# Feed-forward stage in two passes through DRAM, each product as seven block products, in a gated-attention layer on eight cores

## The chip, the cores and the metric

The kernel runs on the eight cores of one Trainium2 chip, four on each of two dies. Every core runs the same program on one of the eight sequences, with a full copy of the weights; the cores exchange nothing. The metric is the device time in microseconds (us) of the slowest core.

## The reference, cut to what matters

x has shape (8, 4096, 1024), all in float32. One layer is gated attention over groups of 256 tokens plus a linear part over the whole sequence, then a feed-forward stage; each is followed by a layer norm without gain.

```python
normed = layernorm(x) * norm_g + norm_b
hv = silu(normed @ W_h + b_h);  v, gate = hv[..., :2048], hv[..., 2048:]
qk = silu(normed @ W_qk + b_qk)                  # 128 wide; four scaled copies: quad_q, lin_q, quad_k, lin_k
attn = relu(quad_q @ quad_k.T / 256 + bias) ** 2 # in groups of 256 tokens
out = gate * (attn @ v + lin_q @ (lin_k.T @ v / 4096))
x = layernorm(x + (out @ W_o + b_o + x))
h = relu(x @ W1 + b1)                            # W1: 1024 x 4096
x = layernorm(x + h @ W2 + b2)                   # W2: 4096 x 1024
```

## The kernel before, in words

It is written directly in engine instructions: one program each for SP (DMA issue), GpSimd, TensorE, ScalarE and VectorE (emit_sync, emit_gpsimd, emit_tensor, emit_scalar, emit_vector). Each engine runs its list in the order written, and waits on semaphores by hand: wt(engine, name, value) holds that engine, and all that stands behind in its list, until the counter is reached. SP's and GpSimd's DMA issues are such instructions too. All matmuls are bf16 with float32 sums in PSUM, which has eight banks of 128x512 (pb0 to pb7).

**First stage** (128 units u): x is loaded, normed, transposed into nfm, which stays in SBUF, and v and qk are made (L490, L471); v goes to DRAM (v_sp), the scaled qk too (hd_sp). The sum lin_k.T @ v gathers in four banks (L500). At u = 119 SP loads hring (L277) and the first vb (L282). GpSimd's list holds the norm chain, the heads, and the casting loads of wv, wg and wo.

**Attention**, eight blocks b of 512 tokens. For each of 16 pieces e of 128 features: gate_mm (eight matmuls, L552), gate_silu on ScalarE, quad_mm (five matmuls, L568 and L574), product on VectorE. Then for four tiles of 128 tokens: wo_mm (two halves of 16 matmuls, L586), pre2 (adds xr, L827), statistics, x2_bf16, transposes (L599), x2_evict to xfmst (L709), x2_f32 (L715). SP stores x2 (x2_sp) and its transpose (xfm_sp). x_plus (L819) stands in VectorE's list among the products, after e = 8 to 11, and waits for the load of xr. TensorE's quad_mm waits for the product two pieces before. GpSimd adds b2 to x2 (L443) ahead of its store, and issues the loads of the later stage: one of eight pieces of w1 at the start of blocks 1 to 7 (L428; the last at L437), and in blocks 0 to 3 two of eight pieces of w2 (L432), cast from float32 to bf16 on the way, into a DRAM copy w2_sp. As SBUF comes free at the end of block 7, SP loads xfm and the parts w2a, w2b, w2c.

**Feed-forward**, eight blocks of 512 tokens. Up: 32 groups of eight matmuls (L638), each followed by a Relu on ScalarE (L741) that leaves h1 in SBUF. Down: for four tiles and two halves 32 matmuls (L661), VectorE adds xr (L870), statistics, norm (L876), store. w1 and w2 both stay in SBUF.

Of the kernel before, what the change touches and what calls it, by code (L numbers as in the profile page):

```python
# [7 lines left out]
F32 = mybir.dt.float32  # L8
# [12 lines left out]
NT = 32  # L21
# [45 lines left out]

def build_program():
# [17 lines left out]
    w1_h = din("w1", [8, 128, 4096])  # L86
    w2_h = din("w2", [2, 128, 16384])
# [8 lines left out]
    w2_sp = dtmp("w2_sp", [2, 128, 16384], BF16)  # L96
# [37 lines left out]
    hst = at("hst", o + 82944, 2 * 1536, BF16)
# [3 lines left out]
    vb = at("vb", o + 32768, 4 * 2048, BF16)  # L138
    hring = at("hring", o + 49152, 2 * 1536, BF16)
    bo = at("bos", o + 56320, 1024, F32)  # L140
    b2 = at("b2s", o + 60416, 1024, F32)
    x2bf = at("x2bf", o + 64512, 2 * 1024, BF16)
    xfmst = at("xfmst", o + 68608, 2 * 1024, BF16)
    linkv = at("linkv", o + 72704, 2048, BF16)
    gate = at("gate", o + 76800, 3 * 512, F32)
    sims = at("sims", o + 82944, 512, F32)
    attnT = at("attnT", o + 84992, 2 * 1024, BF16)

    w2b = at("w2b", o, 8192, BF16)
    w2c = at("w2c", o + 32768, 8192, BF16)  # L150
    xfm = at("xfm", o + 72704, 2 * 4096, BF16)

    pb = []
    for i in range(8):
        if i == 6:
            pb.append(nc.alloc_psum_tensor("pb6", [128, 1024], BF16))
        else:
            pb.append(nc.alloc_psum_tensor(f"pb{i}", [128, 512], F32))
    pT = pb[6]
# [5 lines left out]
    def sems(name, n):  # L165
# [64 lines left out]
    def emit_sync(sy):  # L230
# [70 lines left out]
        sy.dma_start(out=b2[:], in_=bass.AP(b2_h.tensor, 0, [[0, 128], [1, 1024]])).then_inc(d_b2, 16)  # L301
# [665 lines left out]
```

## Time and profile before

| | us |
|---|---|
| runs (slowest core of each) | 1868.9, 1869.16, 1908.08; median 1869.16 |
| profiled execution: span of its slowest core (core 4) | 1874.3 |
| spans of its eight cores | 1816.8 to 1874.3 |
| TensorE matmul busy (core 4) | 1732.2 (92%) |
| VectorE, ScalarE, GpSimd busy | 549.0, 467.2, 272.5 |

The profile is of one execution, and its span runs from the first to the last instruction of a core; no other time of that execution is recorded, so sums are made against the span. PE is TensorE's matmuls, PEld its weight loads, DVE VectorE, ACT ScalarE, POOL GpSimd, SP the engine that issues most DMAs. Matmul durations overlap, so that a matmul of 0.38 us can follow the one before it after 0.22. PEclk is the granted TensorE clock as a share of 2.4 GHz. "idle before, releaser" is the time that an engine stood still ahead of an instruction, and what ended it.

### The profile page before, as it was taken

Reading aid. Unit: us, or ns where it says so; the run is one execution under the profiler, and the core shown is the slowest. Engines: PE = TensorE matmul, PEld = TensorE weight load, DVE = VectorE, ACT = ScalarE, POOL = GpSimd, SP = SyncE. Lnnn points to the kernel's source line nnn. Section 1 sums busy time; section 2 is a strip of 40 time slices with the busy share of each in tenths; the row PEclk is TensorE's granted clock in tenths of the full one; section 3 lists DMA queues with packets and bytes.
Section 4 is the critical chain, followed back from the end, with each engine's and each line's share of the span. In section 5 each row is a group of like instructions: output and inputs, shape, how many; then the busy total and the mean of one; then the engine's idle time right before and its main releaser. Section 6 shows DMA issues by size and latency. Waiting matters only on the chain.

```text
span 1874.3 us, 24212 instructions; the slowest of 8 cores (1816.8 to 1874.3 us)
## 1 busy us (share of the span) xinstructions
PE 1732.2 (92%) x8441; PEld 823.0 (44%) x8576; DVE 549.0 (29%) x947; ACT 467.2 (25%) x715; POOL 272.5 (15%) x416
## 2 busy tenths in 40 slices
PE   1799899799788799999998999999999999999998
PEld 0344444355344345445543444444444444444443
DVE  1556454343424254444430110202011020201102
ACT  0344344223131222322323022130312203031120
POOL 2424222003021130230230000101000010100001
PEclk9899999899798899999999999999999999999999
DMA  9457761845564734434474110200111010110201
GB/s 185 125 147 181 160 167 76 163 118 120 131 120 130 146 116 129 134 116 126 128 232 128 46 68 34 79 23 34 57 46 68 24 65 33 48 57 12 79 1 45
DMA packets 49557, 182.53 MB, mean 97 GB/s; under 512 B 5408, under 2 KB 9504, under 8 KB 44320
## 3 DMA queue, kind: packets, MB, share of 16 engines
q1 hardware_dynamic: 45552, 151.35, 23.8%
q0 software_dynamic: 3888, 29.62, 11.8%
q8 instruction: 74, 1.21, 0.3%
q14 instruction: 43, 0.35, 0.1%
HBM read 148.71 MB, written 70.25 MB: 117 GB/s over the span
## 4 chain that ended last, share of the span: by engine, by line
PE 80%; DMA 13%; DVE 2%; issue 2%; POOL 1%; ACT 1%; SPq 0%; DVEq 0%; POOLq 0%; ACTq 0%
PE pb L661 23%; PE pb L638 23%; PE pb L586 11%; PE pb L490 9%; PE pb L552 7%; DMA xr<-x 6%; DMA xt<-x 3%; PE pb L574 2%; DMA xfm_sp<-xfmst 1%; DMA hring<-hd_sp 1%; PE pb L500 1%; DMA v_sp<-vst 1%; PE pb L568 1%; PE pb L471 1%; DVE bnst L208 1%
## 5 line engine op out<-in xcount | busy, mean ns | idle before, releaser
L638 PE MATMUL pb<-xfm,w1s 128*128 128x512 bf16 x2048 | 445.1, 380 | 9.5 <-ACT h L741 9.5
L741 ACT ACTIVATE h<-pb,prms 128x512 bf16<-128x512 f32 x256 | 175.8, 687 | 651.0 <-PE pb L638 651.0
L638 PEld LDWEIGHTS pb<-xfm,w1s 128*128 128x128 bf16 x2048 | 200.5, 98 | 252.1 <-issue 12.1
L870 DVE TENSOR_TENSOR xr<-pb,xr 128x512 f32<-128x512 f32 x64 | 44.3, 692 | 727.1 <-PE pb L661 727.1
L490 PE MATMUL pb<-wvs,nfm 128*128 128x512 bf16 x999 | 248.8, 390 | 7.0 <-DVE vtmp L803 5.5
L552 PE MATMUL pb<-nfm,wgs 128*128 128x512 bf16 x994 | 244.5, 388 | 1.9 <-DVE gated L811 0.2
L661 PE MATMUL pb<-w2a,h 128*128 128x512 bf16 x1000 | 228.9, 379 | 1.3
L586 PE MATMUL pb<-wos,gated 128*128 128x512 bf16 x1000 | 223.8, 379 | 1.3
L218 POOL TENSOR_SCALAR veps<-mv 128x1 f32<-128x1 f32 x96 | 21.7, 227 | 1318.3 <-DVE mv L213 1316.9
L490 PEld LDWEIGHTS pb<-wvs,nfm 128*128 128x128 bf16 x1024 | 101.0, 100 | 125.2 <-issue 22.5
L661 PEld LDWEIGHTS pb<-w2a,h 128*128 128x128 bf16 x1024 | 100.2, 98 | 120.8
L586 PEld LDWEIGHTS pb<-wos,gated 128*128 128x128 bf16 x1024 | 99.8, 98 | 114.0
L699 ACT ACTIVATE gate<-pb,prms 128x512 f32<-128x512 f32 x128 | 87.9, 687 | 246.0 <-PE pb L552 196.6
L552 PEld LDWEIGHTS pb<-nfm,wgs 128*128 128x128 bf16 x1024 | 101.9, 100 | 100.9 <-issue 8.1
L811 DVE TENSOR_TENSOR gated<-pb,gate 128x512 bf16<-128x512 f32 x128 | 88.2, 691 | 161.9 <-ACT gate L699 82.1
L689 ACT ACTIVATE vst<-vtmp 128x512 bf16<-128x512 f32 x128 | 80.2, 630 | 199.1 <-DVE vtmp L803 177.8
L803 DVE TENSOR_TENSOR vtmp<-pb,bvs 128x512 f32<-128x512 f32 x128 | 88.4, 691 | 130.9 <-PE pb L490 123.6
L661 PE MATMUL pb<-w2c,h 128*128 128x512 bf16 x504 | 120.5, 379 | 0.4
L661 PE MATMUL pb<-w2b,h 128*128 128x512 bf16 x496 | 120.1, 379 | 0.8
L443 POOL TENSOR_TENSOR xr<-xr,b2s 128x1024 f32<-128x1024 f32 x32 | 75.4, 2355 | 84.4 <-ACT xr L715 84.4
L715 ACT ACTIVATE xr<-xr,nmr,rstd 128x1024 f32<-128x1024 f32 x32 | 39.7, 1240 | 172.4 <-DVE x2bf L835 172.4
L574 PE MATMUL pb<-attnT,vb 128*128 128x256 bf16 x512 | 79.8, 280 | 0.7 <-issue 0.6
(57 smaller groups left out, 1000.9 us busy)
## 6 DMA issues: line engine op xcount, KB each, us to landing
xt<-x SPq DMA_DIRECT2D x32, 512.0 KB, 5.7
v_sp<-vst SPq DMA_DIRECT2D x32, 512.0 KB, 7.3
vb<-v_sp SPq DMA_DIRECT2D x32, 512.0 KB, 6.3
xr<-x SPq DMA_DIRECT2D x32, 512.0 KB, 15.1
x_sp<-xr SPq DMA_DIRECT2D x32, 512.0 KB, 2.7
xr<-x_sp SPq DMA_DIRECT2D x32, 512.0 KB, 6.9
out<-xr SPq DMA_DIRECT2D x32, 512.0 KB, 2.6
w_sp<-w POOLq DMA_DIRECT2D x8, 1024.0 KB, 26.1
```

The costliest lines, as they stand in the source:

```text
L443: gp.tensor_tensor(xr[:, i * 1024:(i + 1) * 1024], xr[:, i * 1024:(i + 1) * 1024], b2[:], ALU.add).then_inc(S["s_x2b"], 1)
L490: mm = te.matmul(pb[4 + u % 2][:], nfm_tok(t, c), wv[:, s * 4096 + c * 512:s * 4096 + (c + 1) * 512], start=(c == 0), stop=(c == 7))
L552: mm = te.matmul(pb[4 + n % 2][:], wg[:, w_:w_ + 128], nfm[:, o_:o_ + 512], start=(c == 0), stop=(c == 7))
L574: mm = te.matmul(ps[:, g * 256:(g + 1) * 256], vb[:, v_:v_ + 128], attnT[:, a_:a_ + 256], start=False, stop=(j == 1), skip_group_check=True)
L586: mm = te.matmul(pb[2 + h][:], gated[:, k * 512 + i * 128:k * 512 + (i + 1) * 128], wo[:, h * 8192 + k * 512:h * 8192 + (k + 1) * 512], st ...
L638: mm = te.matmul(pb[4 + n % 2][:], w1[:, w_:w_ + 128], bass.AP(xfm, x_, [[8192, 128], [1024, 4], [1, 128]]), start=(c == 0), stop=(c == 7))
L661: mm = te.matmul(ps[:], h1[:, ci * 512 + i * 128:ci * 512 + (i + 1) * 128], w_, start=(ci == 0), stop=(ci == 31))
L689: sc.activation(vst[:, o_:o_ + 512], vtmp[:, (u % 3) * 512:(u % 3 + 1) * 512], AF.Silu).then_inc(S["s_vsi"], 1)
L699: sc.activation(gate[:, (n % 3) * 512:(n % 3 + 1) * 512], pb[4 + n % 2][:], AF.Silu, bias=prm[:, P_BG + e:P_BG + e + 1]).then_inc(S["s_gsi ...
L741: sc.activation(h1[:, ci * 512:(ci + 1) * 512], pb[4 + n % 2][:], AF.Relu, bias=prm[:, P_B1 + ci:P_B1 + ci + 1]).then_inc(S["s_h1"], 1)
L803: ve.tensor_tensor(vtmp[:, (u % 3) * 512:(u % 3 + 1) * 512], pb[4 + u % 2][:], bv[:, s * 512:(s + 1) * 512], ALU.add).then_inc(S["s_vad"], 1)
L811: ve.tensor_tensor(gated[:, e * 512:(e + 1) * 512], pb[n % 2][:], gate[:, (n % 3) * 512:(n % 3 + 1) * 512], ALU.mult).then_inc(S["s_gat"], 1)
```

## The change

The feed-forward stage becomes two passes over all tokens. The up pass makes h1 for all 4096 tokens and stores it in DRAM (h1_sp); the down pass reads it back. In each pass a product of matrices is cut into 2x2 blocks and made from seven block products (Strassen) in place of eight.

*Up pass.* 64 groups n = 16 B + i: B is one of four pairs of token blocks (1024 tokens), i one of 16 feature pairs (128 f and 128 (f + 16)), in the order GORD. A group is seven products of four matmuls (128x512 each) into five banks. The seven operand matrices of the tokens (2 loaded, 5 formed by VectorE's x_sum, each in two halves of 128x1024 bf16) are made once per B. The seven of the weights stand in w1s, 16 pieces of 3584 columns that stay for the pass: two by ScalarE casts (w1_casts), five by GpSimd (w1_sums), from raw float32 pieces of 1 MB that SP loads into two pairs of buffers. Six of the 16 pieces are made in the attention blocks 3 to 7 and the rest during the first groups. After the products ScalarE copies two banks out, VectorE forms six sums, ScalarE makes four Relu into h1st; SP stores that every second group.

*Down pass.* w2s, 16 pieces made in the last 16 groups in the same way (w2_casts, w2_sums), takes the room of w1s. 16 pairs p of token tiles: seven products of 16 matmuls each into three banks (two sets of three in turn), from hp (2 MB, loaded per pair, three buffers) and four sums hs by VectorE (h_sum, 128x2048 bf16). VectorE adds each bank to yr (the x2 tile, to which GpSimd has added b2) while some banks gather on (add_down); then statistics, norm and store as before. GpSimd no longer adds b2 in the attention blocks, issues no loads there, and w2_sp is gone.

*Memory.* xt, n0, vb, wo, ident and the small tensors move to other addresses; the transposes use bank 6 as before.

```diff
+GORD = [3, 4, 5, 6, 7, 8, 0, 1, 2, 9, 10, 11, 12, 13, 14, 15]
+UP_OPS = ((2,"c",True), (4,"e",True), (1,"b",True), (3,"d",True), (0,"a",True), (5,"c",False), (6,"d",False))
+BANK = {"c": 0, "e": 1, "b": 2, "d": 3, "a": 4}
+DN_OPS = ((0,"a",True), (4,"d",True), (5,"a",False), (1,"c",True), (6,"a",False), (2,"d",False), (3,"a",False))
 # SP
+        def load_w1(i):
...
+            if i >= 2 and i not in (6, 7):
+                wt(sy, "s_w1p", 5 * (i - 1))
+                wt(sy, "s_w1c", 2 * (i - 1))
+            sy.dma_start(out=dst[:], in_=w1_h[GORD[i], :, :]).then_inc(d_w1[i % 2], 16)
+        def load_xop(B):
...
+            if B == 1:
+                for i in range(4):
+                    wt(sy, d_x2o[i], 16 * NB)
...
         for b in range(NB):
             if b:
                 for t in range(4 * b, 4 * b + 4):
                     load_xr(t)
+            if b == 2:
+                load_w1(0)
+                load_w1(1)
             wt(sy, "s_q", 16 * b + 16)
...
+                load_xop(0)
+                load_w1(6)
             for t in range(4 * b, 4 * b + 4):
                 store_x2(t)
                 store_xfm(t)
+                if t == 4 * b + 1 and 4 <= b < 7:
+                    load_w1(b - 2)
+                if t == 4 * b and b == 7:
+                    load_w1(5)
+        for n in range(64):
+            B, i = divmod(n, 16)
+            if i == 0 and B < 3:
+                load_xop(B + 1)
+            if B == 0 and i < 9:
+                load_w1(7 + i)
+            if n == 47:
+                load_w2(0)
+                load_w2(1)
+                wt(sy, "s_up", 7 * 48)
...
+                sy.dma_start(out=hp[0][:], in_=h1_sp[0, :, :]).then_inc(d_hp[0], 16)
+            if B == 3 and 1 <= i < 15:
+                load_w2(i + 1)
+            if n % 2:
+                store_h1(n // 2)
...
+        wt(sy, "s_up", 7 * 64)
+        wt(sy, "s_h1", 4 * 64)
+        load_yr(0, 0)
+        for k in range(2):
+            wt(sy, d_h1[k], 16 * 16)
+        load_yr(0, 1)
+        sy.dma_start(out=b2[:], in_=bass.AP(b2_h.tensor, 0, [[0, 128], [1, 1024]])).then_inc(d_b2, 16)
...
 # GpSimd: w1_sums(0..2) after blocks 3 to 5, (3) and (4) after block 6, the rest after block 7
+            gp.tensor_tensor(w[:, 2 * 512:3 * 512], b12, b22, ALU.subtract).then_inc(S["s_w1p"], 1)
+            gp.tensor_tensor(w[:, 3 * 512:4 * 512], b21, b11, ALU.subtract).then_inc(S["s_w1p"], 1)
+            gp.tensor_tensor(w[:, 0:512], b11, b22, ALU.add).then_inc(S["s_w1p"], 1)
+            gp.tensor_tensor(w[:, 5 * 512:6 * 512], b11, b12, ALU.add).then_inc(S["s_w1p"], 1)
+            gp.tensor_tensor(w[:, 6 * 512:7 * 512], b21, b22, ALU.add).then_inc(S["s_w1p"], 1)
 # TensorE
+            for j, (op, bank, new) in enumerate(UP_OPS):
...
+                if op == 3:
+                    wt(te, "s_sum", 6 * (n - 1) + 5)
+                if op == 0:
+                    wt(te, "s_cpy", 2 * (n - 1) + 1)
+                if op == 5:
+                    wt(te, "s_sum", 6 * n + 1)
+                if op == 6:
+                    wt(te, "s_sum", 6 * n + 2)
+                ps = pb[(5 * n + BANK[bank] + 7) % 8]
+                for c in range(4):
+                    mm = te.matmul(ps[:], w[:, op * 512 + c * 128:op * 512 + (c + 1) * 128],
+                                   bass.AP(X, op * 2048 + c * 128, [[14336, 128], [512, 4], [1, 128]]),
+                                   start=(new and c == 0), stop=(c == 3), skip_group_check=True)
 # ScalarE, group n
+            copy_out(n)
+            relu_out(n, 0)
+            relu_out(n, 1)
+            if n == 0:
+                x2_f32(NT - 1)
+                x2_evict(NT - 1)
+                w1_casts(5)
+            relu_out(n, 2)
+            relu_out(n, 3)
+            if 1 <= n < 11:
+                w1_casts(5 + n)
+            if B == 3:
+                w2_casts(i)
 # VectorE, last attention block and group n
+                if b == NB - 1:
+                    for j in ((), (0, 1, 2), (3, 4, 5, 6), (7, 8, 9))[i]:
+                        x_sum(0, j)
                 pre2(t, 0)
...
+            sums(n)
+            if B < 3 and 5 <= i < 15:
+                if B == 0 and i == 11:
+                    wt(ve, "s_w1p", 80)
+                    wt(ve, "s_w1c", 32)
+                x_sum(B + 1, i - 5)
 # VectorE, pair p
+            for j in range(7):
...
+                add_down(p, j)
+                if j == 0 and p:
+                    norm3(p - 1, 1)
+                if 1 <= j < 5 and p + 1 < 16:
+                    h_sum(p + 1, j - 1)
+                if j == 5:
+                    stats3(p, 0)
+                if j == 6:
+                    if p < 15:
+                        norm3(p, 0)
+                    stats3(p, 1)
```

## Rows read from the trace of the kernel before

**Rows 1.** The cores: span and mean granted clock of two of the eight.

```profile
core 0: 1816.8 us, clock 0.986
core 4: 1874.3 us, clock 0.976
```

**Rows 2.** The page's chain that ended last, share of the span by engine.

```profile
PE 80%; DMA 13%; DVE 2%; issue 2%; POOL 1%; ACT 1%; SPq 0%; DVEq 0%; POOLq 0%; ACTq 0%
```

**Rows 3.** A feed-forward block: us; PE, PEld, DVE, ACT, POOL busy; PEclk; DMA share, GB/s.

```profile
1203.66:1314.17 110.51, 110.19 (x507) 50.10 (x512) 14.77 (x24) 21.98 (x32) 6.34 (x12) 1.00 0.13 48
```

**Rows 4.** Stretches: attention blocks 1 to 4, columns as in rows 3.

```profile
446.00:533.33 87.33, 73.25 (x367) 36.27 (x373) 32.48 (x48) 19.92 (x25) 15.42 (x21) 0.88 0.58 126
533.33:618.49 85.16, 72.42 (x367) 36.22 (x373) 32.48 (x48) 19.88 (x25) 15.51 (x20) 0.92 0.57 129
618.49:700.37 81.88, 70.23 (x366) 35.32 (x372) 32.48 (x48) 19.79 (x25) 15.50 (x20) 0.94 0.59 134
700.37:770.30 69.93, 67.71 (x366) 34.85 (x372) 32.64 (x48) 19.80 (x24) 14.19 (x18) 1.00 0.41 127
```

**Rows 5.** Waits of VectorE and TensorE: total us, times, longest.

```profile
DVE xr L819 <- DMA xr<-x: 52.4, 6, 13.3
PE pb L568 <- DVE gated L811: 33.5, 7, 9.6
```

**Rows 6.** DMA issues: queue, count, KB each, median us to landing.

```profile
w_sp<-w POOLq DMA_DIRECT2D x8, 1024.0 KB, 26.1
v_sp<-vst SPq DMA_DIRECT2D x32, 512.0 KB, 7.3
xfm<-xfm_sp SPq DMA_DIRECT2D x8, 1024.0 KB, 5.3
b2s<-b SPq DMA_DIRECT2D x1, 512.0 KB, 11.9
```

**Rows 7.** Time line of TensorE at the end of the first stage: start, us.

```profile
356.43 0.58 PE L512 MATMUL pb<-hring 128*128 128x256 bf16 x2 [11.24 <-DMA hring<-hd_sp]
356.81 3.14 PE L490 MATMUL pb<-wvs,nfm 128*128 128x512 bf16 x8
```

**Rows 8.** Time line at the start of feed-forward, ScalarE and TensorE.

```profile
989.81 1.01 ACT L709 COPY xfmst<-pb 128x1024 bf16<-128x1024 bf16 x1 [9.79 <-DMA xfm_sp<-xfmst]
991.55 8.79 PE L638 MATMUL pb<-xfm,w1s 128*128 128x512 bf16 x34 [9.55 <-ACT h L741]
```

**Rows 9.** DMA, 940 to 995 us, and two stretches, columns as in rows 3.

```profile
DMA packets 2092, 13.45 MB, mean 245 GB/s; under 512 B 226, under 2 KB 226, under 8 KB 996
958.00:966.00 8.00, 7.95 (x44) 3.86 (x44) 4.05 (x8) 2.25 (x2) 3.89 (x5) 1.00 0.85 166
974.00:982.00 8.00, 8.00 (x43) 3.53 (x41) 0.81 (x1) 3.54 (x5) 2.73 (x4) 1.00 0.97 365
```

**Rows 10.** Instructions by line and form: count, busy us, mean ns, idle before.

```profile
L741 ACT ACTIVATE h<-pb,prms 128x512 bf16<-128x512 f32 x256 | 175.8, 687 | 651.0 <-PE pb L638 651.0
L689 ACT ACTIVATE vst<-vtmp 128x512 bf16<-128x512 f32 x128 | 80.2, 630 | 199.1 <-DVE vtmp L803 177.8 <-DMA v_sp<-vst 21.1
L405 POOL TENSOR_SCALAR hst<-qkf,gs,bs 128x512 bf16<-128x512 f32 x16 | 12.1, 767 | 0.0
L819 DVE SCALAR_TENSOR_TENSOR xr<-xr,bos 128x1024 f32<-128x1024 f32 x32 | 38.9, 1217 | 52.4 <-DMA xr<-x 52.4
```

**Rows 11.** Time line of GpSimd and VectorE in the last attention block.

```profile
955.53 2.35 POOL L443 TENSOR_TENSOR xr<-xr,b2s 128x1024 f32<-128x1024 f32 x1 [2.26 <-ACT xr L715]
956.09 0.69 DVE L827 TENSOR_TENSOR xr<-pb,xr 128x512 f32<-128x512 f32 x1 [2.04 <-PE pb L586]
```

**Rows 12.** Time line: hand-over from VectorE to ScalarE, and two Relu in a row.

```profile
960.59 0.80 DVE L835 TENSOR_SCALAR x2bf<-xr,mv,rstd 128x1024 bf16<-128x1024 f32 x1
961.49 1.24 ACT L715 ACTIVATE xr<-xr,nmr,rstd 128x1024 f32<-128x1024 f32 x1 [3.98 <-DVE x2bf L835]
990.72 1.27 ACT L741 ACTIVATE h<-pb,prms 128x512 bf16<-128x512 f32 x2
```

More of the change, by code:

```diff
@@ L139, in build_program @@
[L139 to L150, printed above, removed]
@@ L151, in build_program @@
-    xfm = at("xfm", o + 72704, 2 * 4096, BF16)
+    hring = at("hring", o + 32768, 2 * 1536, BF16)
+    bo = at("bos", o + 39936, 1024, F32)
+    x2bf = at("x2bf", o + 48128, 2 * 1024, BF16)
+    xfmst = at("xfmst", o + 52224, 2 * 1024, BF16)
+    linkv = at("linkv", o + 56320, 2048, BF16)
+    gate = at("gate", o + 60416, 3 * 512, F32)
+    sims = at("sims", o + 66560, 512, F32)
+    attnT = at("attnT", o + 68608, 2 * 1024, BF16)
+    slot_of = [f * 7168 for f in range(9)] + [114688 + i * 7168 for i in range(4)] + [o + i * 7168 for i in range(3)]
@@ new lines, in emit_gpsimd, with add_b2 @@
+        for k in range(16):
+            w2_sums(k)
+        def add_b2(p):
+            for r in range(2):
+                k = 2 * p + r
+                i = k % 4
+                gp.wait_ge(d_x2r[i], 16 * (k // 4 + 1))
+                if k == 0:
+                    gp.wait_ge(d_b2, 16)
+                gp.tensor_tensor(yr[i][:], yr[i][:], b2[:], ALU.add).then_inc(S["s_yb"], 1)
+        add_b2(0)
+        add_b2(1)
+        for p in range(16):
+            rs_chain(gp, 2 * NT + 2 * p)
+            rs_chain(gp, 2 * NT + 2 * p + 1)
+            if p + 2 < 16:
+                add_b2(p + 2)
@@ L666, in emit_scalar @@
+        for p in range(16):
+            down_pair(p)
     def emit_scalar(sc):
@@ L732, in emit_scalar, with copy_out @@
                     x2_evict(4 * b + i - 1)
[L734 to L742 removed]
+        def copy_out(n):
+            for k, bank in ((0, "e"), (1, "b")):
+                wt(sc, "s_up", 7 * n + 2 + k)
+                wt(sc, "s_sum", 6 * (n - 1) + 4 - k)
+                sc.copy(cps[k][:], pb[(5 * n + BANK[bank] + 7) % 8][:]).then_inc(S["s_cpy"], 1)
@@ new lines, in stats3, with norm3 @@
+        def stats3(p, r):
+            wt(ve, "s_add", 7 * p + 6 + r)
+            bn_stats(ve, yr[(2 * p + r) % 4], 2 * NT + 2 * p + r)
+        def norm3(p, r):
+            k = (2 * NT + 2 * p + r) % 8
+            y = yr[(2 * p + r) % 4]
+            wt(ve, "s_rs", 2 * NT + 2 * p + r + 1)
+            ve.tensor_scalar(y[:], y[:], mv[:, 2 * k:2 * k + 1], rstd[:, k:k + 1],
+                             ALU.subtract, ALU.mult).then_inc(S["s_no3"], 1)
+        for j in range(4):
+            h_sum(0, j)
@@ new lines, in emit_vector @@
+        for p in range(16):
+            for j in range(7):
+                if j == 6 and p == 15:
+                    norm3(p, 0)
[8 more added lines that the diff above has]
+                    if p < 15:
+                        norm3(p, 0)
+                    stats3(p, 1)
```

490 lines of the change are left out of this document (334 added, 156 removed).

## The prediction

> **What bounds the kernel now.** I read the spans of the cores first, then the page's chain, the stretches, the waits and the time lines of the places where TensorE stands still. All cores run one program, yet core 0 is 57.5 us shorter than core 4, the slowest [rows 1]; so something besides arithmetic sets the end. TensorE is 80% of the chain and transfers are 13% [rows 2]. The two kinds of time lie apart. A feed-forward block takes 110.51 us at full clock with VectorE busy for 14.8, ScalarE for 22.0 and GpSimd for 6.3 of it [rows 3]: 512 matmuls at 110.51/512 = 0.2158 us, with nothing else to be had. The attention blocks show the other kind: three of them need 87.3, 85.2 and 81.9 us, a later one 69.9 for the same work, and in the three the granted clock falls to 0.88 to 0.94 [rows 4]. The waits say why: VectorE stood 52.4 us before x_plus (L819) for the load of xr, and with it TensorE 33.5 us at L568 [rows 5]. GpSimd had just put two w2 casts on the DMA engines, each landing 26.1 us after issue [rows 6].
>
> **The change, part by part.** Terms are for the profiled execution (1874.3 us); the median of the runs, 1869.16, is 5.1 lower, and I subtract that at the end.
>
> *Fewer matmuls.* Up: 64 groups of 28 = 1792, where 2048 stood; down: 16 pairs of 112 = 1792 for 2048. Same shapes and one LDWEIGHTS each as before, and waits that are already met cost nothing in the 0.2158 [rows 3]. -512 x 0.2158 = **-110.5**. A group is then 6.04 us, a pair 24.2 us.
>
> *The w2 copy in DRAM goes, and with it the DMA queue in front of xr.* Blocks 1 to 3 together lose (87.33 + 85.16 + 81.88) - 3 x 69.93 = 44.6 us against block 4, which still had its w1 load and no w2 [rows 4]. The first two w2 casts also stand ahead of the hring load: TensorE idle 11.24, then eight matmuls in 3.14 where 8 x 0.2158 is 1.73, that is near the 1.2 GHz level [rows 7]; 12 us. In their place SP loads six raw w1 pieces of 1 MB, the first two behind the xr loads on the same queue. I take all, **-56.5**; the ends are 0 and -57.
>
> *The stall at the start of feed-forward goes.* x2_evict waited 9.79 us for its store of xfmst, TensorE 9.55 for h, and then 34 matmuls took 8.79 us instead of 7.34 [rows 8]. There xfm and both halves of w2 were loaded beside the stores, 13.45 MB in all [rows 9]. Now 2 MB of operands and two 1 MB pieces take their place; what is late next is the operand load itself. **-11**, ends 0 and -11.
>
> *Operand sums in the last attention block.* Ten x_sum of 128x1024 stand before pre2 of its last three tiles, and wait for 2 MB issued when the last quad product is done. At 365 GB/s and at 166 [rows 9] that is 6 to 13 us of transfer; VectorE gets there 9 us after. No row has an all-bf16 two-input sum: the bounds are 0.6 us (half of 1.22, two elements at a time) and 1.22 (L819) [rows 10]; I take 0.9. Four of them, two pre2 (L827, 0.69 each [rows 11]) and the statistics just fill a tile's 6.9 us of matmuls, so a late load comes through once: **+3** (0 to +7).
>
> *The product group as a loop.* Per group ScalarE does two copies and four Relu, VectorE six sums from PSUM (0.69 each, as L827 [rows 11]), GpSimd nothing or the weights. Without casts the loop that comes back on itself runs: copy e, copy b (0.69 each, L741), then four further sums on VectorE, the last sum, Relu (0.63, L689) [rows 10], with hand-overs of about 0.1: VectorE's x2bf ended at 961.39, ScalarE began at 961.49 [rows 12]. Two Relu back to back took 1.27 together [rows 12], so one follows 0.6 after the one before it; VectorE's I take alike. Then 0.6 + 0.7 + 0.1 + 4 x 0.6 + 0.7 + 0.1 + 0.6 = 5.2 us, under 6.04: TensorE sets the pace. With two weight casts (0.6 each) behind the last Relu it is 6.4: +0.36 a group. This holds for ten groups of the first sixteen (n = 1 to 10) and for the last sixteen. The first group also has x2_f32 (1.24) and x2_evict (1.01) [rows 8, 12] between its Relu: **+2** (1 to 4).
>
> *Weight feed, first sixteen groups.* w1_sums is five two-input GpSimd operations on 512 elements. No row has that size: 1024 elements take 2.35 (L443) [rows 11], a one-input operation on 512 takes 0.77 (L405) [rows 10]. So the bounds are 0.77 and 2.35; I take 1.3, half of L443 and a little of fixed cost, since it is the same operation. Five make 6.5 us, about the loop's 6.4. The piece after next may be loaded only when this one is summed and cast; 1 MB lands in 5.3 us (xfm) [rows 6], 7 behind an h1 store. (6.5 + 7)/2 = 6.75 is then the pace of a double buffer, and ScalarE stands in w1_casts when it is missed, with the copies and Relu behind it, VectorE's sums behind those, and TensorE last. Sums run some ten us ahead of need, but VectorE's x_sum after group 11 waits for the last of them with only 2 us to spare. 9 pieces x 0.7, 2 for the first of them, which queues behind 2 MB of operands for the next block, 2 for that x_sum: **+10** (3.5 to 52, from 10 x 0.36 and from 9 x (5 x 2.35 - 6.04)).
>
> *Weight feed, last sixteen groups.* w2_sums is a copy (0.77), four sums and two waits on itself: 6.3 us. In 97 us 14 pieces, 8 MB of h1 and 2 MB of the first hp move, 25 MB or 260 GB/s, where the busiest stretch of the old kernel moved 245 with its DMA engines full [rows 9]. Pace 6.6 instead of 6.04, 16 x 0.56 = 9, and the last w2_sums ends some 3 us after TensorE wants it: **+12** (5.6, from 16 x 0.36, to 75, from 16 x (0.77 + 4 x 2.35 + 0.4 - 6.04) + 3).
>
> *Start of the down pass.* The first add_down needs yr plus b2. SP issues yr only after the last Relu, waits until the last h1 store (1 MB) has landed, and issues yr and b2 behind it. The 512 KB v_sp store lands in 7.3, b2 in 11.9 behind four loads, xfm in 5.3 [rows 6]. 2.4 + 6 + 6 + one add_b2 of 2.4 + 0.7 = 17.5 us after the up pass, while products 0 and 4 keep TensorE for only 6.9; the third product waits, about 10 us, and half-clock matmuls follow. **+12** (4 to 18). From pair 1 on VectorE needs per pair seven adds (4.8), four h_sum (at most 2.4 each, twice L819), two statistics and two norms (5), under 20 of 24.2; a sum that TensorE waits for has 3.45 us of another product in front of it. Tail as before: 0.
>
> Sum: -110.5 - 56.5 - 11 + 3 + 2 + 10 + 12 + 12 = -139, that is 1735.3 for a profile and **1730 us** for the median.
>
> A rule on the first feed term. GpSimd's add at 955.53 kept its 2.35 us while VectorE's sum from PSUM ran inside it [rows 11]. The Trainium skill, "SBUF — State Buffer", section "SBUF: two separate sides", says that VectorE and GpSimd share one pair of ports, held for a whole instruction, when VectorE reads two inputs from SBUF. By it the six PSUM sums disturb nothing, with which 2.35 agrees; x_sum would hold w1_sums up. Six x_sum before the last w1_sums, at 0.9, would make the 10 us about 15. No run here shows that pair of operations.
>
> **The rivals.**
> *The DMA engines bound both feeds.* For it: 245 GB/s with the engines full, 166 in one stretch [rows 9]. Against: 365 in another, in the same crowd of loads. At 166 GB/s the last sixteen groups' 25 MB take 152 us (+55 instead of +12), the first sixteen's 20 MB 120 (+23 instead of +10): 1730 + 56 = 1786.
> *The attention stalls stay*, because other transfers collide with xr. For it: even block 4 keeps the DMA engines busy for 0.41 of the time, and the raw pieces come on SP's own queue. Against: with one w1 load in it block 4 lost nothing, and its clock was full [rows 4]. 1730 + 56 = 1786.
> *The loop is longer than 6.04 in all groups*, by hand-overs of 0.25 instead of 0.1 and no overlap at the ends: 6.7 in 38 groups, 7.1 in the rest, about +40: 1770. This is also the case in which the saving in matmuls is given back as waits.
> *Slower: GpSimd is held out while VectorE works.* VectorE is busy 4.2 of 6.04 us, so 1.3 would become 1.3/0.31 = 4.2. Each 0.1 us on the operation lengthens the feed by 9 x 0.5 + 15 x 0.4 = 10.5 us; at the 1024-element price of 2.35 the result is 1840, from 2.6 us on it is no better than before, at 4.2 it is 2030. Against it stand the 2.35 with a VectorE sum inside [rows 11].
>
> **How the numbers follow.** Forecast 0.55 (own range 1705 to 1760), DMA bound 0.17, long loop 0.12, attention stalls stay 0.08, GpSimd at the 1024 price 0.05, held out 0.03. About 2% (37 us) is what a measurement of this kernel can tell from no change. Faster holds the first four cases, 0.92; within 2% the fifth, 0.05; slower 0.03. Low end: with every cost at its small end the sum is -164, that is 1705, and 5 less for the difference between profile and median, which need not be the same: 1700. High end: the DMA case with half of the long loop's 40: 1806.
>
> **What would show it.** Right: no idle time of TensorE over 3 us between 330 and 940 us and blocks 1 to 3 at 70; groups 17 to 47 of the up pass at 6.04 us, the cast groups at 6.4 to 6.8 with ScalarE as the releaser; w1_sums operations at 1.3 us; one idle of TensorE of some 10 us at the third product of the down pass, released by VectorE; pairs at 24.2. Wrong: GpSimd operations over 2 us, ScalarE waiting for w2in in most of the last sixteen groups, or xr loads that still land after 30 us.

## The result and the profile after

The median is 1720.36 us (four runs, 1719.6 to 1763.0) beside 1870.51 for the kernel before on the same chip: ratio 0.920, 95% interval 0.9185 to 0.9218. That is faster by 8%, 10 us below the forecast of 1730 and inside its own range. The profiled execution took 1720.22, its longest span is 1718.7. In some of the later runs the four cores of one die had a lower granted clock; there I compare the slowest of cores 0 to 3, which for the changed kernel is 1716.0 to 1718.7. The later runs were made on three chips, and the changed kernel ran again on only one of them (the section on the losses that are left), so a few us between the others and this result decide nothing.

Two of the eight cores, the answer to [rows 1]:

```profile
core 0: 1703.8 us, clock 0.993
core 1: 1718.7 us, clock 0.985
```

The chain that ended last by engine, the answer to [rows 2]:

```profile
PE 81%; DMA 7%; DVE 4%; issue 3%; POOL 3%; ACT 2%; SPq 0%; DVEq 0%; POOLq 0%; ACTq 0%
```

The cores now lie 15 us apart where they lay 57.5, and transfers are 7% of the chain where they were 13. Stretches of core 1 (columns of [rows 3]): attention blocks 1 and 2, then the first sixteen groups, groups 16 to 47, the last sixteen, pair 0 of the down pass, and pairs 1 to 15.

```profile
427.50:497.10 69.60, 68.36 (x375) 34.98 (x372) 32.65 (x48) 20.02 (x25) 4.43 (x12) 1.00 0.31 112
497.10:566.70 69.60, 68.36 (x374) 35.11 (x374) 32.64 (x48) 20.06 (x25) 4.43 (x12) 1.00 0.39 142
...
909.65:1018.40 108.75, 100.44 (x459) 43.78 (x457) 71.75 (x110) 73.23 (x119) 70.50 (x58) 0.98 0.56 189
1018.40:1211.79 193.39, 193.39 (x898) 87.69 (x897) 135.79 (x213) 126.27 (x192) 0.00 (x0) 1.00 0.32 113
1211.79:1310.92 99.13, 98.90 (x449) 42.80 (x448) 59.14 (x97) 74.00 (x126) 80.61 (x75) 1.00 0.79 270
1310.92:1347.09 36.17, 27.64 (x113) 11.62 (x112) 21.20 (x19) 2.36 (x4) 17.69 (x10) 0.91 0.59 218
1347.09:1709.70 362.61, 362.61 (x1681) 164.31 (x1679) 223.70 (x281) 0.00 (x0) 115.29 (x118) 1.00 0.48 160
```

The blocks of [rows 4] that took 82 to 87 us take 69.6. Groups 16 to 47 and pairs 1 to 15 are solid matmul at full clock: 193.39/896 = 0.2158 us, the price of before, and 362.61/15 = 24.17 us a pair. What is left over lies in three places: the first sixteen groups (108.75 us where 16 groups at 6.04 are 96.7), the last sixteen (99.13, with 74.00 of ScalarE and 80.61 of GpSimd in it), and the seam between the passes (pair 0 takes 36.17). The xr loads of block 1, median us to landing:

```profile
xr<-x SPq DMA_DIRECT2D x4, 512.0 KB, 6.2
```

and the line of x_plus (L1057), whose idle time before it is 0.0 where VectorE had waited 52.4 [rows 5]:

```profile
L1057 DVE SCALAR_TENSOR_TENSOR xr<-xr,bos 128x1024 f32<-128x1024 f32 x32 | 38.9, 1215 | 0.0
```

Time lines of GpSimd and TensorE where the weight feed is late (L538 is the first of w1_sums, L799 the up product, L1122 the first sum of banks):

```profile
934.68 1.26 POOL L538 TENSOR_TENSOR w1s<-w1jb 128x512 bf16<-128x512 f32 x1 [8.06 <-DMA w1jb<-w]
...
937.24 13.81 PE L799 MATMUL pb<-xop,w1s 128*128 128x512 bf16 x56 [2.69 <-DVE sm L1122]
```

and at the seam (L837 down product, L567 last of w2_sums, L579 the add of b2, L1168 h_sum, L1179 add_down):

```profile
1319.64 0.59 PE L837 MATMUL pb<-w2s,hp 128*128 128x512 bf16 x1 [5.32 <-POOL w2s L567]
1320.02 4.91 PE L837 MATMUL pb<-w2s,hs 128*128 128x512 bf16 x16
1328.14 5.30 PE L837 MATMUL pb<-w2s,hs 128*128 128x512 bf16 x16 [3.21 <-DVE yr L1179]
...
1317.44 1.95 POOL L567 TENSOR_TENSOR w2s<-w2ib,w2s 128x512 bf16<-128x512 f32 x1
1324.87 4.64 POOL L579 TENSOR_TENSOR yr<-yr,b2s 128x1024 f32<-128x1024 f32 x2 [5.47 <-DMA b2s<-b]
...
1318.30 2.17 DVE L1168 TENSOR_TENSOR hs<-hp,hs 128x2048 bf16<-128x2048 bf16 x1
...
1330.22 1.22 DVE L1168 TENSOR_TENSOR hs<-hp 128x2048 bf16<-128x2048 bf16 x1
```

The waits are those of the forecast, 8.5 us of them, with matmuls behind them that ran in part at the 1.2 GHz level (16 in 4.91 us, where 3.45 is full). New is that GpSimd's adds take 1.95 for the usual 1.16 to 1.27, and VectorE's h_sum 2.17 for 1.22, as long as the two overlap.

### The profile page after: what moved, and what is told of

It reads as the page before. It is cut to its first block, busy times and chain, and to the rows that moved or that the text cites. A ratio compares the mean times of both kernels' runs of the same rounds, so it can differ in the third digit from the quotient of the medians.

```text
span 1718.7 us, 26148 instructions; the slowest of 8 cores (1703.8 to 1718.7 us)
## 1 busy us (share of the span) xinstructions
PE 1622.6 (94%) x8064; PEld 768.3 (45%) x8064; DVE 949.8 (55%) x1483; ACT 569.6 (33%) x907; POOL 459.1 (27%) x560
## 4 chain that ended last, share of the span: by engine, by line
PE 81%; DMA 7%; DVE 4%; issue 3%; POOL 3%; ACT 2%; SPq 0%; DVEq 0%; POOLq 0%; ACTq 0%
PE pb L837 22%; PE pb L799 14%; PE pb L726 12%; PE pb L630 12%; PE pb L692 11%; DMA xt<-x 3%; PE pb L714 3%; PE pb L708 2%; PE pb L640 1%; DMA w1jb<-w 1%; PE pb L611 1%; DVE bnst L224 1%; PE pb L739 1%; DVE bnst L225 1%; PE pb L600 1%
## 5 line engine op out<-in xcount | busy, mean ns | idle before, releaser
L799 PE MATMUL pb<-xop,w1s 128*128 128x512 bf16 x1792 | 392.6, 380 | 8.5 <-DVE sm L1122 8.5
L799 PEld LDWEIGHTS pb<-xop,w1s 128*128 128x128 bf16 x1792 | 173.7, 98 | 226.5 <-issue 22.9
L837 PE MATMUL pb<-w2s,hs 128*128 128x512 bf16 x1024 | 229.4, 382 | 3.2 <-DVE yr L1179 3.2
L958 ACT ACTIVATE h1st<-sm,prms 128x512 bf16<-128x512 f32 x256 | 175.2, 716 | 107.5 <-DVE sm L1134 74.7
L234 POOL TENSOR_SCALAR veps<-mv 128x1 f32<-128x1 f32 x96 | 22.6, 235 | 663.2 <-DVE mv L229 661.8
L837 PE MATMUL pb<-w2s,hp 128*128 128x512 bf16 x768 | 171.5, 379 | 5.3 <-POOL w2s L567 5.3
L837 PEld LDWEIGHTS pb<-w2s,hs 128*128 128x128 bf16 x1024 | 100.9, 99 | 126.5 <-issue 7.7
L1179 DVE TENSOR_TENSOR yr<-pb,yr 128x512 f32<-128x512 f32 x112 | 77.4, 691 | 143.9 <-PE pb L837 135.1
L579 POOL TENSOR_TENSOR yr<-yr,b2s 128x1024 f32<-128x1024 f32 x32 | 85.2, 2667 | 153.3 <-DMA yr<-x_sp 147.7
L837 PEld LDWEIGHTS pb<-w2s,hp 128*128 128x128 bf16 x768 | 75.2, 98 | 96.3 <-issue 5.8
L1122 DVE TENSOR_TENSOR sm<-pb,cpe 128x512 f32<-128x512 f32 x64 | 44.2, 691 | 112.5 <-PE pb L799 86.6
```

The source lines that it names most:

```text
L579: gp.tensor_tensor(yr[i][:], yr[i][:], b2[:], ALU.add).then_inc(S["s_yb"], 1)
L799: mm = te.matmul(ps[:], w[:, op * 512 + c * 128:op * 512 + (c + 1) * 128], bass.AP(X, op * 2048 + c * 128, [[14336, 128], [512, 4], [1, 12 ...
L837: mm = te.matmul(ps[:], lhs, w2s[k][:, op * 512:(op + 1) * 512], start=(new and k == 0), stop=(k == 15), skip_group_check=True)
L958: sc.activation(dst, src, AF.Relu, bias=prm[:, col:col + 1]).then_inc(S["s_h1"], 1)
L1179: ve.tensor_tensor(y[:, h * 512:(h + 1) * 512], pb[banks[bank]][:], y[:, h * 512:(h + 1) * 512], ALU.add).then_inc(S["s_add"], 1)
```

## Experiments

### What stood in front of xr

Four kernels. The first puts the eight w2 copies back into the changed kernel:

```diff
         for b in range(NB):
+            if b:
+                wt(gp, "s_g", 16 * b)
+            if b < 4:
+                for k in (2 * b, 2 * b + 1):
...
+                    gp.dma_start(out=w2_sp[h, :, j * 4096:(j + 1) * 4096], in_=...).then_inc(d_w2p, 16)
             for t in range(4 * b, 4 * b + 4):
                 rs_chain(gp, NT + t)
```

> The changed kernel (1720.4 us) with the eight casting copies of w2 put back where the kernel before had them: GpSimd issues two of eight 2 MB pieces at the start of attention blocks 0 to 3, float32 to bf16, DRAM to DRAM. Nobody reads the copy; only the transfers are tested. My theory (these copies stood in front of hring and xr on the DMA engines): what the three blocks and the start of attention lost comes back, 44.6 + 12 = 56.6 us, that is 1765 to 1780 us, blocks 1 to 3 at 82 to 88 us instead of 69.6, xr landing after 25 us or more. Rival (the blocks lost their time to the add of b2 on GpSimd or to the w1 casts, which are gone as well): 1720 to 1730 us and xr landings under 10 us.

Measured: 1762.8 in all, but 1721.3 for the slowest of cores 0 to 3 (1721 to 1727 in most runs), 3 to 9 more than the changed kernel. The copies alone cost the blocks nothing (the second row of the table below): my theory, in this form, fell. A plain copy (w2_sp in float32) came beside it:

> As the run before, but the eight copies stay float32: no cast, and 16 MB written instead of 8, from the same queue at the same places. If the bytes on the DMA engines are the cost, it is at least that of the casting copy: +55 to +75 us, 1775 to 1795. If the cast is the cost (many 2-byte elements), the plain copy is cheaper though it moves a third more: under +25 us, below 1745.

1803.9, or 1749.1 on cores 0 to 3 (1760 and 1772 in the other two runs): the bytes count, not the cast; without the cast it is dearer by 28 or more. So I put the w1 cast back as well, which stood ahead of the copies in blocks 1 to 3:

```diff
+                if b in (1, 2, 3):
+                    gp.dma_start(out=w1_sp[b - 1, :, :], in_=...).then_inc(d_w2p, 16)
```

> The changed kernel with all that GpSimd loaded in attention blocks 0 to 3 of the kernel before: the two casting w2 copies a block, now with the old address pattern (rows 64 KB apart), and in blocks 1 to 3 the 2 MB w1 cast ahead of them, here into DRAM where nobody reads it. After the run with the w2 copies alone my theory is a threshold: a block loses what xr lands later than about 21 us after issue. There xr landed after 16 to 19 us and the blocks lost nothing on the undisturbed die (+7 in all, from the wait for hring). With 6 MB instead of 4 MB in front, xr lands after 25 to 35 us: 3 x (5 to 14) + 7 to 12, that is 1740 to 1772 us, and the xr landing less 21 is what each block lost. Rival (the w1 cast does not matter, as block 4 of the kernel before had one and lost nothing): within 5 us of the run with the copies alone, xr under 20 us.

1792.2, or 1756.4 on cores 0 to 3 in the profiled execution (1746 to 1791 in seven of the other eight), with the loss in attention again. Waits of VectorE and TensorE on core 3 between 340 and 700 us:

```profile
DVE xr L1071 <- DMA xr<-x: 28.9, 3, 11.0
...
PE pb L722 <- DVE gated L1063: 18.4, 4, 7.4
```

and the landing of its casts and of xr between 400 and 520 us:

```profile
w_sp<-w POOLq DMA_DIRECT2D x6, 1024.0 KB, 22.8
xr<-x SPq DMA_DIRECT2D x7, 512.0 KB, 30.1
```

Core by core, the landing of xr tells the loss. Attention runs from the first gate product to the first up product; the last column adds up what three landings exceed 21 us by.

| kernel, core | xr landing, blocks 1, 2, 3 (us) | attention | more than 556.6 | over 21 |
|---|---|---|---|---|
| changed, 0 | 6.3, 6.2, 5.9 | 556.6 | 0 | 0 |
| w2 copies, 2 | 17.4, 20.5, 17.9 | 556.6 | 0 | 0 |
| copies and w1 cast, 1 | 22.0, 21.7, 22.3 | 556.5 | 0 | 3.0 |
| copies and w1 cast, 3 | 29.7, 30.3, 25.6 | 580.4 | 23.8 | 22.6 |
| before, 0 | 25.3, 26.1, 26.2 | 574.6 | 18.0 | 14.6 |
| before, 4 | 36.6, 34.6, 33.4 | 602.9 | 46.3 | 41.6 |
| before without the copies (next run), 4 | 14.3, 13.0, 12.7 | 558.9 | 2.3 | 0 |

The loss begins where xr lands 21 to 22 us after issue. Counted as bytes read and written, the two casting copies of a block (6 MB) stay about under that; the plain copies (8 MB) and the copies with the w1 cast (9 MB) go past it. On all eight cores of these kernels the last two columns agree to within 5 us, except on cores 4 to 7 of the plain copies, which lost 6 to 11 us more. That what is lost beyond the last column goes with the lower clock behind such stalls [rows 4] is likely, but wasn't measured apart.

The run with the w1 cast changed a second thing: its copies read w2 in rows 64 KB apart, as in the kernel before, where the run with the copies alone read without gaps. Block 0, which has no w1 cast, tells the two apart: its second copy landed after 17.2 to 23.6 us with the wide rows and after 17.2 to 24.0 without them, so the rows don't matter.

Late xr explains half of the 57.5 us between the cores [rows 1]: attention took 28.3 us longer on core 4 than on core 0. Another 26.2 lie ahead of it; core 0 began attention at 341.8 us, core 4 at 368.0, 11.2 of it the wait for hring [rows 7]. Why the same transfers land later on some cores is not shown. The traces give a hint: counted from each core's own first instruction, cores 0 and 1 of the kernel before issue them 13 to 18 us apart and xr lands after 24 to 27 us; in each of the pairs 2 and 3, 4 and 5, 6 and 7 they are issued at most 6.5 us apart, and xr lands after 32 to 37.

The fourth is the kernel before without the w2 copy, where GpSimd casts w2 straight into SBUF at the end of block 7:

```diff
-                for k in (2 * b, 2 * b + 1):
-                    gp.dma_start(out=w2_sp[h, :, ...], in_=w2_h[h, :, ...]).then_inc(d_w2p[k], 16)
+            if b == NB - 1:
+                wt(gp, "s_gat", 16 * NB)
+                load_w2(0, 0)
+                load_w2(2, 0)
...
```

> The kernel before (1870) without the copy of w2 in DRAM and nothing else of the change: GpSimd casts w2 straight from the input into its place in SBUF when that comes free at the end of block 7. My theory: the 56.6 us of attention stalls go; the entry of feed-forward now reads 16 MB of float32 instead of 8 MB of bf16, so its stall of some 11 us stays or grows by up to 20: 1814 to 1835 us. That would be over a third of the whole gain of 150 without one product of seven. Rival (the stalls belong to something else that the change removed): 1860 to 1880.

1839.3, ratio 0.986 (0.982 to 0.990). The first up products of core 4, the core of the rows before:

```profile
914.60 3.79 PE L631 MATMUL pb<-xfm,w1s 128*128 128x512 bf16 x16
923.92 6.11 PE L631 MATMUL pb<-xfm,w1s 128*128 128x512 bf16 x16 [5.53 <-ACT h L734]
930.32 3.62 PE L631 MATMUL pb<-xfm,w1s 128*128 128x512 bf16 x16
954.01 47.86 PE L631 MATMUL pb<-xfm,w1s 128*128 128x512 bf16 x208 [20.08 <-ACT h L734]
```

Feed-forward begins at 914.6 where it began at 970.9: 56.3 us, the term of the prediction; the w1 casts stayed in this kernel. The entry gives part of it back: 25.6 us of waiting for 9.55 [rows 8], and about 4 of matmuls below full clock behind it (208 in 47.86 us, where 44.9 is full). What is left, 36, is what the span of core 4 lost (1874.3 to 1838.3). The slowest core of the kernel before took 1865 to 1872 us on this chip, so the median fell by less, to 4 us above my range.

### What a product in place of two halves is worth

The up pass with eight products, the rest of the change kept:

```diff
-            for j, (op, bank, new) in enumerate(UP_OPS):
+            for j, qd in enumerate((1, 2, 3, 0)):
...
+                for k in range(2):
...
+                    for c in range(4):
+                        mm = te.matmul(ps[:], w[...], bass.AP(X, ...), start=(k == 0 and c == 0), stop=(k == 1 and c == 3), ...)
...
```

> The changed kernel with the up pass made of eight block products in place of seven (32 matmuls a group in four banks, Relu straight from PSUM; no operand sums, no weight sums, no copies out and no sums of banks; GpSimd and ScalarE only cast). The down pass stays. My theory: 64 x 4 x 0.2158 = 55.2 us more of matmuls, and the feed losses of the first sixteen groups (10 us) and the last sixteen (3) and 1 for operand sums go: +41, 1757 to 1767 us. Rival (a product of seven saves less than its matmuls, because the clock or hidden waits take part of it back): under +25, below 1745.

1777.9, ratio 0.952 (0.949 to 0.954); cores 0 to 3 1758.4 to 1762.9 in all runs, inside the range of my theory where the median isn't. TensorE's line on core 1, with busy time and idle time before it:

```profile
L785 PE MATMUL pb<-xop,w1s 128*128 128x512 bf16 x2048 | 442.4, 379 | 0.0
```

2048 matmuls without a gap, 442.7 us from first to last; seven products took 401.3 on core 1 of the changed kernel. The difference of 41.4 is 55.2 less the losses of the two feeds (11.6 and 2.4, in the table at the end), as worked out. So three quarters of the arithmetic saved in this pass arrive.

### GpSimd's price, and who keeps it waiting

```diff
+            gp.tensor_tensor(dead[:], b21, b22, ALU.add).then_inc(S["s_x"], 1)
             gp.tensor_tensor(w[:, 6 * 512:7 * 512], ...)
```

> The changed kernel with one more GpSimd add of 512 elements (1.27 us, into a place that nobody reads) in each of the 11 w1 pieces made after attention and in each of the 16 w2 pieces. My theory (GpSimd sets the pace of both feeds; the price of the prediction, 10.5 us per 0.1 us on each of five operations): +27 us, 1747; the last sixteen groups go from 6.2 to 7.0 or 7.1 us each. Rival (ScalarE's casts or the loads set the pace and GpSimd has room): under +8 us.

1771.8, or 1748 to 1754.5 on cores 0 to 3, +29 to +36 where I expected +27, and from elsewhere. The last sixteen groups of core 1 took 109.3 us for 99.1: 6.91 each, which is w2_sums (5.63) and the new add (1.27). The first sixteen took 133.4 for 108.8, and one wait makes most of it. VectorE on core 1 (L1093 is x_sum):

```profile
958.49 0.69 DVE L1143 TENSOR_TENSOR sm<-pb,sm 128x512 f32<-128x512 f32 x1 [0.19 <-PE pb L805]
959.10 23.49 DVE L1093 TENSOR_TENSOR xop<-xop,xtp 128x1024 bf16<-128x1024 bf16 x1
982.51 0.68 DVE L1128 TENSOR_TENSOR sm<-pb,cpe 128x512 f32<-128x512 f32 x1
...
983.34 6.83 PE L805 MATMUL pb<-xop,w1s 128*128 128x512 bf16 x24 [19.77 <-DVE sm L1128]
...
958.79 1.29 POOL L546 TENSOR_TENSOR w1s<-w1jb 128x512 bf16<-128x512 f32 x1
...
980.75 1.29 POOL L546 TENSOR_TENSOR w1s<-w1ja 128x512 bf16<-128x512 f32 x1
```

A sum that takes 0.68 alone lay 23.49 us, while GpSimd ran its adds one behind another without a gap, and ended 0.55 us after the last of them, when GpSimd had no loaded piece left. On five of the eight cores one x_sum lay 23 to 27 us.

The next two runs differ in one operand. Two dead VectorE adds a group, in the last sixteen groups, with both inputs in SBUF or with one in PSUM:

```diff
+                ve.tensor_tensor(dead[:], biasT[:], biasT[:], ALU.add).then_inc(S["s_x"], 1)
```

```diff
+                ve.tensor_tensor(dead[:], ps["c"][:], biasT[:], ALU.add).then_inc(S["s_x"], 1)
```

> The changed kernel with two more VectorE adds (128x512) in each of the last sixteen groups, ahead of the first and the second sum of banks; both inputs in SBUF, result read by nobody. They lengthen the loop of a group as the next run's do (that one reads one input from PSUM). Theory one (VectorE with two SBUF inputs keeps GpSimd out of their common ports for the whole instruction, as h_sum beside the last w2_sums seemed to show, 1.95 to 2.24 us for 1.27): GpSimd's w2 operations rise from a mean of 1.2 to 1.4 us or more, and its feed from 5.6 to about 7 us a piece; groups at 7 us or more. Rival (the stretched operations came from something else, such as the strided reads of h_sum): they stay at 1.2.

> As the run before, with the first input of the two extra adds read from PSUM. Theory one: GpSimd's operations stay at 1.16 to 1.27 us, and only the longer loop of a group (5.2 + 1.4 us, with the casts some 7) shows, +10 to +16 us. Rival (any VectorE work slows GpSimd): they rise as in the run before.

1778.0 and 1760.1; on cores 0 to 3 1749 to 1759 and 1735 to 1739, 38 and 17 more than 1718 in the profiled executions. Core 1 between 1208 and 1300 us, both inputs in SBUF (L1125 and L1132 the dead adds, L566 and L568 the last two of w2_sums):

```profile
L1125 DVE TENSOR_TENSOR dead<-biasT 128x512 bf16<-128x512 f32 x10 | 13.1, 1312 | 25.2 <-ACT cpe L939 22.6 <-PE pb L800 2.6
L1132 DVE TENSOR_TENSOR dead<-biasT 128x512 bf16<-128x512 f32 x10 | 10.5, 1053 | 0.0
...
L568 POOL TENSOR_TENSOR w2s<-w2ib,w2s 128x512 bf16<-128x512 f32 x5 | 7.1, 1423 | 0.7
L566 POOL TENSOR_TENSOR w2s<-w2s,w2ib 128x512 bf16<-128x512 bf16 x5 | 6.9, 1378 | 0.7
```

and the same lines with one input in PSUM:

```profile
L1125 DVE TENSOR_TENSOR dead<-pb,biasT 128x512 bf16<-128x512 f32 x13 | 9.0, 692 | 33.5 <-ACT cpe L939 33.5
L1132 DVE TENSOR_TENSOR dead<-pb,biasT 128x512 bf16<-128x512 f32 x13 | 8.9, 681 | 0.0
...
L566 POOL TENSOR_TENSOR w2s<-w2s,w2ib 128x512 bf16<-128x512 bf16 x7 | 8.1, 1161 | 1.0
...
L568 POOL TENSOR_TENSOR w2s<-w2ib,w2s 128x512 bf16<-128x512 f32 x6 | 7.0, 1159 | 0.9
```

With PSUM neither engine notices the other (0.69 and 1.16). With SBUF both wait; a piece of w2 takes GpSimd 5.9 to 6.4 us for 5.7, less than the 7 I expected, and a group 8.4. One stretch of the first kernel, core 1:

```profile
1234.58 1.10 DVE L1125 TENSOR_TENSOR dead<-biasT 128x512 bf16<-128x512 f32 x1 [2.56 <-PE pb L800]
...
1236.20 1.04 DVE L1132 TENSOR_TENSOR dead<-biasT 128x512 bf16<-128x512 f32 x1
...
1233.86 1.28 POOL L564 TENSOR_TENSOR w2s<-w2ia 128x512 bf16<-128x512 f32 x1
1235.28 1.42 POOL L566 TENSOR_TENSOR w2s<-w2s,w2ia 128x512 bf16<-128x512 bf16 x1
1236.85 1.42 POOL L568 TENSOR_TENSOR w2s<-w2ia,w2s 128x512 bf16<-128x512 f32 x1
```

GpSimd's L564 ends at 1235.1; the VectorE add, begun at 1234.58, ends 0.6 later, one undisturbed duration. L566 begins meanwhile and ends 1.16 after some 1235.5; the next VectorE add ends 0.6 after L566. Here they take turns by whole instructions. That is what the Trainium skill says in "SBUF — State Buffer", section "SBUF: two separate sides": the pair of ports is an exclusive lock, not a share of bandwidth. The trace agrees, to within 0.15 us.

The second kernel shows the loop too: its groups take 7.45 us, 1.26 more than the 6.19 of the changed kernel for 1.37 of VectorE work. So in the last sixteen groups the hand-over from ScalarE to VectorE and back with two casts sets the pace, not matmuls (6.04), nor GpSimd (5.63).

### The losses that are left

The changed kernel again, and two repairs:

```diff
 # the first sixteen groups: the w1 piece ahead of the operands, x_sum later
-            if i == 0 and B < 3:
-                load_xop(B + 1)
             if B == 0 and i < 9:
                 load_w1(7 + i)
+            if i == 0 and B < 3:
+                load_xop(B + 1)
...
+            if B == 0 and 10 <= i < 15:
+                x_sum(1, 2 * i - 20)
+                x_sum(1, 2 * i - 19)
 # the seam: pair 0 in another order, waits by what is read, b2 earlier
+DN0 = ((0, "a", True), (1, "c", True), (4, "d", True), (5, "a", False), (2, "d", False), (6, "a", False), (3, "a", False))
...
+                        wt(te, "s_w2p", 5 * k + {0: 0, 1: 0, 2: 1, 4: 2, 6: 3, 5: 4, 3: 5}[op])
```

> The changed kernel again, word for word, on the chip on which the three runs below are made. It is the measure for them: 1716 to 1722 us if this chip is as undisturbed as the one of the result. On the chips of the earlier runs the cores of one die showed a lower granted clock in the up pass; if they do so here too, the undisturbed die's slowest core is what I compare: 1716 to 1719 us there.

> The changed kernel with two edits in the first sixteen groups: SP issues the eighth w1 piece ahead of the operands of the next block (GpSimd waited 8.06 us for that piece), and the ten x_sum of that block stand behind groups 10 to 14, two each, in place of one each behind groups 5 to 14, so that most of them no longer run beside w1_sums. My theory (the feed lost its 10 us to the wait for that piece and to VectorE and GpSimd keeping each other from their common ports): 4 to 8 us less than the run above. Rival (ScalarE's casts set the pace there, 6.2 us a group, whatever GpSimd does): 0 to 2 us less.

> The changed kernel with another start of the down pass: in pair 0 the product order is 0, 1, 4, 5, 2, 6, 3; each product waits only for the weight blocks that it reads (ScalarE's casts for 0 and 1); and b2 is loaded ahead of the wait for the last store of h1. My theory (the 12 us lost there are the wait of the first product for all sums of the last w2 piece, 5.3, the wait for yr plus b2, 3.2, and half-clock matmuls): 8 to 11 us less than the run two above. Rival (the last add of b2 still comes after the last sums, so that the wait only moves to the fourth product): 3 to 6 us less.

> Both edits together. If they lie in different places and neither moves the other's wait, the gains add: 12 to 18 us less than the changed kernel, 1702 to 1708 us on an undisturbed chip. If a loss at the start only moves to the next wait, 5 to 8 us less.

The changed kernel took 1722.3 there, ratio 0.9244 (0.9209 to 0.9279). The feed repair: in the profiled execution the first sixteen groups became shorter on every core, by 0.6 to 3.8 us (103.0 to 106.7 without it, 100.8 to 104.0 with it). On core 1 groups 2 to 11 then took 6.19 to 6.47 us each, nearly the loop with casts alone; so the theory had the right kind of wait and too large a size. In the whole time it isn't seen: that execution took 1721.7 and another 1727.0, beside 1720.4 to 1726.1 for the changed kernel. The up pass of core 0 even became 1.6 us longer, from the last sixteen groups, which the repair doesn't touch. The seam: 1732.4, ratio 0.926 (0.921 to 0.931), no gain, where theory and rival had both expected one. Both: 1721.1, ratio 0.923 (0.920 to 0.927), not to be told from the changed kernel. At the seam one sees why; TensorE, GpSimd and SP of core 1 with that repair (L455 loads b2, L449 yr):

```profile
1305.31 7.33 PE L840 MATMUL pb<-w2s,hp 128*128 128x512 bf16 x32
...
1321.86 14.11 PE L840 MATMUL pb<-w2s,hs 128*128 128x512 bf16 x48 [5.27 <-DVE yr L1184]
...
1318.37 4.64 POOL L580 TENSOR_TENSOR yr<-yr,b2s 128x1024 f32<-128x1024 f32 x2 [9.05 <-DMA b2s<-b]
...
1308.36 0.94 SPq L455 DMA_DIRECT2D b2s<-b  x1
```

The first 5.32 are gone: product 0 starts as the up pass ends. But b2, among a store of h1, yr and hp, now takes 9.9 us from issue to landing (6.6 in the changed kernel), the add waits 9.05 for it, and the fourth product 5.27 for the add, with 48 matmuls at 14.11 us (10.36 at full clock) behind it. Three waits were stacked there and I had removed the upper two. A place for b2 that is free earlier would take the third; that wasn't tried.

## Why the prediction was right, point by point

| term | predicted | measured (core 1 against core 4 before) |
|---|---|---|
| 512 matmuls | -110.5 | -110.5: 0.2158 each in groups 16 to 47 and pairs 1 to 15 |
| attention stalls | -56.5 | -61.3: 15.5 at its start, 45.8 in it |
| entry stall | -11 | -11.1: no wait of that kind is left |
| x_sum in the last block | +3 | at most +0.5, inside the 45.8 (attention 557.1, the shortest core 556.6) |
| first group and first feed | +2 + 10 | +11.6: sixteen groups 108.3 for 96.7, without the last transposes, which stood there before too |
| last feed | +12 | +2.4: sixteen groups 99.1 for 96.7 |
| seam | +12 | +12.0: pair 0 36.17 for 24.17 |
| tail | 0 | +1.2 |

That sums to -155.7, and the spans differ by 155.6. The forecast had -139, 16.7 too little: 9.6 in the last feed, 4.8 in attention, 3 in x_sum and 0.5 in smaller terms, less 1.2 in the tail.

*Matmuls, entry*: as worked out. *Seam*: the 12.0 is in part luck. A wait of 5.32 us of the first product for the last w2_sums, of which the forecast had put some 3 into the term before, made up for a wait of the third product for yr plus b2 of 3.21 instead of 10.

*Attention.* The sum stood; the step "the w2 copy in DRAM goes, and with it the DMA queue in front of xr" named half a cause. Block 4 with a w1 load alone lost nothing [rows 4], and from that I gave all the loss to the copies. The runs show that the copies alone lose nothing in the blocks either; the loss is how far xr lands past 21 us, and it took both. Taking the copies away is enough to end it (56.3 us, with the w1 casts kept), so the term was right. Of the 15.5 at the start 11.2 is the wait for hring [rows 7]; the rest isn't traced, and in the changed kernel too the cores begin attention up to 12 us apart (341.6 to 353.7).

*The feeds.* The add took 1.27 us for the 1.3 forecast, x_sum 0.68 alone for 0.9. In the last feed "pace 6.6 instead of 6.04" was mis-sized: 6.19. GpSimd needed 5.63 a piece for 6.3, its pieces landed in 4.9 to 6.7 us for 7; the average of the two, by which the forecast set the pace of a double buffer, is then 5.7, and the loop with casts (6.4 forecast, 6.19 found) is what came through. The price of 10.5 us per 0.1 us was too high for the same reason: GpSimd had 0.56 us a group to spare. In the first feed the parts came out roughly as forecast on core 1: 1.7 us for 2 in the first two groups, 4.4 for 2 in the group behind the piece that queued after the operands (GpSimd waited 8.06 for it), 5.4 in groups 5 to 11 for 9 pieces x 0.7, and none of the 2 for the x_sum after group 11. The long ones among groups 5 to 11 (7.2 to 7.6 us) are those where ScalarE's cast waited 0.6 to 1.3 us for a late piece, the chain that the forecast named. On the other cores the sixteen groups took 103.7 to 107.2 us beside 108.8 on core 1, so the agreement to 0.4 us is of this core.

*The rule on the shared ports.* With 1.72 us for one w1 add and 1.4 to 1.8 for x_sum in the first sixteen groups, the trace shows the pair of operations that the prediction had no row for. The +5 that it would have added came at least in part: on core 1 the six x_sum placed beside w1_sums lay 4.2 us longer than alone in all, and of the 5.4 us that groups 5 to 11 lost only 1.5 was left on that core after the feed repair had moved them. That repair also moved a load, so how much of this is the ports alone no run settles.

*Rivals.* DMA bound: the last sixteen groups moved 270 GB/s, above the 245 (which is a mean over 55 us; a stretch of the same rows moved 365 [rows 9]) and well above the 166 that I had feared, with TensorE 98.90 of 99.13 busy. Long loop, attention stalls that stay, GpSimd held out: ruled out by the 6.04 of groups 16 to 47, by the 69.6 of the blocks, and by 1.27. The last one lies close, though, the other way round: one add more a piece had GpSimd hold VectorE out for a single x_sum.

*"5.1 lower" from profile to median* did not carry over: the changed kernel's profiled execution took 1720.22, 1.5 above its longest span. So the sum for the span, 1735.3, was 16.6 us too high; that taking off 5.1 brought the forecast for the median to within 10 is luck.

*Signs.* Those named for a right forecast held but two: TensorE's longest idle between 330 and 940 us was 2.7 us, blocks 1 to 3 took 69.6, groups 16 to 47 6.04, pairs 24.17; the groups with casts took 6.19 where none waited for a piece, for 6.4 to 6.8, and the idle at the third product was 3.21, for some 10.

## What to carry to other kernels

A load that lands late costs only what exceeds its slack, so a single row that shows "no loss" with one transfer in the queue says nothing about two; read the landing time against the place where it is needed. Between VectorE and GpSimd, count the VectorE sums that read two SBUF inputs (those with one input in PSUM cost nothing here; other forms weren't tested), and place them where GpSimd pauses. When a stall has several reasons stacked, list the landing or end of each before repairing the first.

## What the runs showed of the hardware that was not expected

- A VectorE add with two SBUF inputs can be kept out far beyond one GpSimd instruction: 23 to 27 us on five cores, until GpSimd's unbroken row of adds ended, where in the changed kernel the same x_sum waited at most 1.2 us beyond its 0.68. Why it sometimes gets in between two adds and sometimes not, no run settles.
- The same loads landed 25 us after issue on one core and 35 on another in one execution of the kernel before, later where the other core of a pair (0 and 1, 2 and 3, and so on) issued its own at nearly the same time by its own count; that this is the cause is not shown.
